# Order of stores, rows of maxima and bulk loads around the projection of an attention and mixture-of-experts layer

**Profiler page.** The page is one execution under the profiler, slowest core; times in us unless marked ns, Lnnn a source line. Parts: engine busy times, 40 slices in busy tenths (PEclk is TensorE's granted clock), DMA queues, the critical chain, the costliest instruction groups (busy, mean ns, idle before and its releaser), DMA issues.

```text
span 1619.9 us, 30595 instructions
## 1 busy us (share of the span) xinstructions
PE 1363.3 (84%) x12032; PEld 659.3 (41%) x12032; DVE 1074.9 (66%) x3162; ACT 742.6 (46%) x1204; POOL 242.9 (15%) x294
## 2 busy tenths in 40 slices
PE   6888589999999999999999999997930059999990
PEld 4454123333333333332333333321820059999980
DVE  4467467878777778777777787750789933333335
ACT  2333346456556556456456455565410023444444
POOL 3223100000000000000000000000400024444435
PEclk9998889999999999999999999999965579999995
DMA  6874912312212212212212200001778029989868
GB/s 184 262 228 159 260 64 50 77 57 60 68 57 62 65 57 64 63 57 64 64 57 64 64 5 6 9 8 30 237 272 276 0 84 248 252 237 261 232 167 318
DMA packets 157167, 196.35 MB, mean 121 GB/s; under 512 B 29440, under 2 KB 117504, under 8 KB 155936
## 3 DMA queue, kind: packets, MB, share of 16 engines
q1 hardware_dynamic: 147808, 181.81, 36.5%
q0 software_dynamic: 9216, 12.59, 3.9%
HBM read 149.75 MB, written 48.75 MB: 123 GB/s over the span
## 4 chain that ended last, share of the span: by engine, by line
PE 69%; DVE 13%; ACT 6%; DMA 4%; SPq 3%; issue 3%; POOL 2%; ACTq 0%; POOLq 0%; DVEq 0%
PE banks L1329 14%; PE banks L1318 13%; PE banks L1276 13%; PE banks L1503 12%; PE banks L1290 5%; ACT probs L749 5%; PE banks L1518 3%; DVE dump L923 3%; DVE top_i L1063 2%; DVE top_v L1060 2%; DVE logits L1067 2%; PE banks L1436 2%; PE banks L1250 2%; DVE mpart L927 2%; DMA q_split<-parts 1%
## 5 line engine op out<-in xcount | busy, mean ns | idle before, releaser
L749 ACT ACTIVATE probs<-banks 128x1024 f32<-128x1024 f32 (+3 forms) x640 | 538.4, 893 | 435.9 <-PE banks L1290 319.5
L923 DVE CUSTOM_DVE_ANT_0 dump<-banks,bq 128x512 f32<-128x512 f32 (+3 forms) x896 | 520.6, 630 | 143.7 <-PE banks L1318 141.6
L1318 PE MATMUL banks<-K,Q 96*128 96x512 bf16 (+3 forms) x1280 | 438.4, 353 | 40.0 <-DMA Q<-row_max 20.7
L1276 PE MATMUL banks<-Q,K 99*128 99x512 bf16 (+3 forms) x1280 | 404.3, 351 | 14.7 <-ACT probs L749 11.5
L1329 PE MATMUL banks<-probs,Vs 128*32 128x512 f32 (+3 forms) x2560 | 300.2, 541 | 0.2 <-ACT probs L749 0.2
L1318 PEld LDWEIGHTS banks<-K,Q 96*128 96x128 bf16 x1280 | 124.3, 98 | 342.9 <-DVE mpart L923 156.0
L927 DVE TENSOR_REDUCE mpart<-banks 128x1 f32<-128x512 f32 (+3 forms) x384 | 190.0, 551 | 76.8 <-PE banks L1318 76.2
L1503 PE MATMUL banks<-xgT,w 128*128 128x128 f32 x1536 | 195.4, 286 | 1.2 <-DVE xgT L1122 1.2
L1276 PEld LDWEIGHTS banks<-Q,K 99*128 99x128 bf16 x1280 | 121.7, 98 | 177.3 <-ACT probs L749 106.4
L1503 PEld LDWEIGHTS banks<-xgT,w 128*128 128x128 f32 x1536 | 186.3, 198 | 9.6 <-issue 9.6
L808 ACT ACTIVATE hid<-banks,b_c 128x128 f32<-128x128 f32 x384 | 109.4, 368 | 152.2 <-PE banks L1503 152.2
(11 more groups left out here) (138 smaller groups left out, 1072.5 us busy)
## 6 DMA issues: line engine op xcount, KB each, us to landing
w<-L_ffn_W SPq DMA_DIRECT2D x48, 1024.0 KB, 6.6
bq<-bias_wide SPq DMA_DIRECT2D x8, 2048.0 KB, 8.4
w<-L_ffn_W SPq DMA_DIRECT2D x48, 256.0 KB, 9.7
v_groups<-v_st SPq DMA_DIRECT2D x8, 1024.0 KB, 8.4
Vs<-v_groups SPq DMA_DIRECT2D x8, 1024.0 KB, 5.7
q_split<-parts SPq DMA_DIRECT2D x48, 128.0 KB
k_split<-parts SPq DMA_DIRECT2D x48, 128.0 KB
Q<-q_split SPq DMA_DIRECT2D x32, 192.0 KB, 3.0
```

Source lines behind the costliest of these rows:

```text
L749: nc.scalar.activation(probs[:, kt % 2, half, :, q0:QB], ps[:, 2 * half:2 * half + 2, q0:QB], ACT.Exp).then_inc(s["exp_done"], 1)
L923: V.tensor_tensor_reduce(out=dump[:, place, 0:width], in0=bank[:, 0:width], in1=bq_of[p][:, h, col:col + width][:, ::-1], scale=1.0, scala ...
L1276: last = mm(ps[:, h, q0:QB], lhsT=Ks[p][0:ROWS + MROWS, h, kt * P:(kt + 1) * P], rhs=Qs[p][0:ROWS + MROWS, h, qb * QB + q0:(qb + 1) * QB], ...
L1318: mm(ring_bank(g, (t, h))[:, 0:(hi - lo) * P], lhsT=Qs[p][0:ROWS, h, i * P:(i + 1) * P], rhs=Ks[p][0:ROWS, h, lo * P:hi * P], start=True, ...
```

**Starting point.**

| what | value |
|---|---|
| median of three runs | 1624.5 us (1624.14 to 1626.89) |
| the profiled execution, its time | 1621.91 us |
| its span in the profile | 1619.9 us |
| TensorE busy over the span | 84% |
| VectorE, ScalarE, GpSimd busy | 66%, 46%, 15% |
| 121 to 150 us (end of the projection): TensorE busy, granted clock, DMA | 25.15 of 29 us, 0.84, 165 GB/s |
| 170 to 207 us (group 0): the same | 16.21 of 37 us, 0.74, 272 GB/s |
| 207 to 250 us (group 0): the same | 42.87 of 43 us, 0.90, 54 GB/s |
| 300 to 400 us: the same | 97.66 of 100 us, 1.00, 59 GB/s |
| loads of the experts' weights, each | 1024 KB and 256 KB |

**Task.**

```python
# x: (2, 2048, 256), 16 heads of 16
q, k, v = (heads(x @ W.T + b) for W, b in ((WQ, bQ), (WK, bK), (WV, bV)))
scores = einsum('bhqd,bhkd->bhqk', q, k) / 4 + rel_bias
attn = softmax(where(causal, scores, -inf))
x = layernorm(x + merge(einsum('bhqk,bhkd->bhqd', attn, v)) @ WO.T + bO)
vals, idx = top_k((x @ Wr.T).T, 128)            # 48 experts
h = gelu(einsum('ecd,esdm->ecsm', x[idx], W1) + b1)
y = (einsum('ecsm,esmk->ecsk', h, W2) + b2) * softmax(vals)
x = layernorm(x + scatter_add(y, idx))
```

**Change tried.** The store and the load of a unit's maxima become two functions. In the projection all stores of a tile stand first, the store of the maxima ahead of the fourth; the load of the maxima and the bulk loads for group 0 stand behind the store of the values. Of the loads for group 1 only two chunks and the bias table stay ahead of group 0; the rest are issued within group 0, behind the stores of its first two blocks of attention. The first three experts' weights are issued in the third group (g == 2). The sync engine no longer waits for the constant rows (`pads`); TensorE does, ahead of each group's first scores. GpSimd splits the maxima of the third unit before it fills the constant rows of `K1`, not after.

```diff
+            def store_rows(g, qb):
                 unit = NQB * g + qb
                 sp.wait_ge(s["m_copied"], unit + 1)
                 sp.dma_start(m_dram[bass.ds(unit, 1)].rearrange("u r t -> (u r) t"),
                              m_rows[:, :]).then_inc(s["mrow_stored"], 16)
+
+            def load_rows(g, p, qb):
+                unit = NQB * g + qb
                 sp.wait_ge(s["mrow_stored"], 16 * unit + 16)
                 sp.dma_start(Qs[p][ROWS:ROWS + MROWS, :, qb * QB:(qb + 1) * QB],
...
+            def max_rows(g, p, qb):
+                store_rows(g, qb)
+                load_rows(g, p, qb)
...
                 max_rows(g, p, 2)
                 store_att(g, hg, p, 0)
+                if g == 0:
+                    load_chunk(0, 1, 2)
+                    load_chunk(0, 1, 3)
                 store_att(g, hg, p, 1)
+                if g == 0:
+                    load_bias_k(0, 1)
+                    load_values(0, 1)
+                if g == 2:
+                    for n in range(LOW):
+                        expert_load(sp, n, n)
                 if has_two_on:
...
                 store_split(n, 0)
+                store_split(n, 1)
+                store_split(n, 2)
+                if n in (4, 6):
+                    store_rows(0, (n - 4) // 2)
+                store_split(n, 3)
+                store_values(n)
+                if n in (4, 6):
+                    load_rows(0, 0, (n - 4) // 2)
                 if 1 <= n <= 4:
                     for j in range(4):
                         sp.wait_ge(split_stored[j], 48 * n)
-                    wait(sp, s["pads"], 1)
                     load_chunk(0, 0, n - 1)
                 if n == 5:
                     for u in range(2):
                         sp.wait_ge(v_stored[u], 16 * 2)
                     load_bias_k(0, 0)
                     load_values(0, 0)
-                store_split(n, 1)
-                store_split(n, 2)
-                if n == 4:
-                    max_rows(0, 0, 0)
-                if n == 6:
-                    max_rows(0, 0, 1)
-                store_split(n, 3)
-                store_values(n)
...
-            sp.wait_ge(s["pads"], 2)
-
-            for c in range(4):
-                load_chunk(0, 1, c)
+            load_chunk(0, 1, 0)
             load_bias_q(0, 1)
-            load_bias_k(0, 1)
-            load_values(0, 1)
-            for n in range(LOW):
-                expert_load(sp, n, n)
+            load_chunk(0, 1, 1)
             phase(0, 0, 0)
...
             pool.wait_ge(s["msplit"], 8)
             pool.wait_ge(s["s3_done"], 32)
+            split_max(2)
+            pool.wait_ge(s["msplit"], 12)
...
-            pool.wait_ge(s["bias_stored"], 32)
             nc.gpsimd.memset(K1[ROWS:P, :, :].rearrange("p h t -> p (h t)"), 1.0).then_inc(s["pads"], 1)
             pool.wait_ge(s["pads"], 2)
-            for unit in range(2, NQB):
-                split_max(unit)
-            for unit in range(NQB, NQB * GROUPS):
+            for unit in range(3, NQB * GROUPS):
                 split_max(unit)
...
                         if qb == 0:
                             pe.wait_ge(group_loaded[p], 40 * (g - p) + 80)
+                            pe.wait_ge(s["pads"], p + 1)
```

More of the change, by code:

```diff
@@ L419, in store_values @@
                     v_st[:, u].rearrange("p g t h e -> p g (t h e)")).then_inc(v_stored[u], 16)
-            def max_rows(g, p, qb):
+            def store_rows(g, qb):
                 unit = NQB * g + qb
```

**Forecast.** The prediction took TensorE to set the time in the attention groups, stopping once inside group 0. Its sum was 1624.5 - 20.7 - 8 - 2 - 1 = about 1593 us, range 1583 to 1606.

**After the run.** The edit saved 2.4% of the run time.

The changed kernel took 1586.8 us (median of four runs, 1582.9 to 1589.7) where the kernel before took 1625.7 us beside it: a ratio of 0.976, 95% interval 0.9733 to 0.9786, so 38.9 us less. Its profiled execution took 1589.7 us, with a span of 1587.7 us. It is the slowest of the four, and the profiled execution before, of 1621.91 us, is faster than all four that the median before is taken from, so the two traces lie 32.2 us apart and not 38.9.

A forecast was written before the change was run, and what follows sets the result against it.

The forecast's parts named there:

- the whole stall: Group 0 of the attention, TensorE's wait before the third block's score matmul: all 20.7 us would go.
- The matmul at which the prediction saw TensorE stop: Score matmul L1318, third block of queries in group 0: needs its rows of maxima, starts at 206.93, ready near 186.2.
- When the maxima land: Group 0, third block: behind about 3.7 MB at 272 GB/s, counted from 158.6 us, the store lands near 172.5.
- the margin forecast: Group 0, third block: the maxima's load lands near 175 us, ahead of the matmul's ready time of 186.
- The clock behind the stall: TensorE in group 0 after the stall: the clock of 0.90 there gives some 1 us.
- the bulk loads moving behind the stores: Projection: with stores first, 8 of 12.1 us of ScalarE's idle time come back.
- the maxima's round trips: Projection, sync queue waiting on the first maxima with stores of the same tile behind: 2 us gained.
- the two waits before tile 6's first parts: Projection, ScalarE idle 6.74 and 5.39 us: the stores freeing its buffers were queued around bulk loads.
- The third group: Third attention group: what moves there finds the DMA at a fifth of its time and should cost nothing.
- the way to a slower kernel that the prediction named: Third group's last rows and each next tile's first store held up, together over 33 us, ending at 1630; slower 0.03.

**Why the prediction was right, and which of its terms were mis-sized.**

The prediction was 1593 us with a range of 1583 to 1606; the change measured 1586.8 us against 1625.7 us before. It took off the whole stall and was right in that; it gave the gain in the projection to the wrong one of two causes, and too little to the clock.

**The main cause.** TensorE stood still for 20.7 us in group 0 because a 12 KB store of row maxima stood behind some 10 MB of loads that nothing needed yet, in the one queue of the sync engine. With only what follows the projection changed the kernel took 1600.5 us against 1624.0, 23.5 us less, and the wait was gone. The prediction took off the whole 20.7 us, and this step held: the changed kernel has no such wait. With only the first three experts' weights taken from ahead of the store, the wait fell to 10.7 us, so the weights made about half of it. The rest is the loads for group 1 and their late start: the sync engine waited 7.0 us for GpSimd to fill constant rows before it issued them. The change also drops that wait and moves the fill behind the split of the maxima, but the stall goes without this: with both put back in the changed kernel, no wait for the maxima came back. Whether it would have shortened the stall by itself was not run. The matmul at which the prediction saw TensorE stop is one for the maxima of a later step, the first in order behind the wait for the rows; the scores that need the rows start 0.4 us behind it (207.33 us), so nothing hangs on this.

That the bytes ahead of a small store set its landing is seen on the store itself. It allowed its load after 13.6 us when the 6512 KB for group 1 had been issued in the 15.5 us ahead of it (182.97 to 196.52 us, in the run with only the weights moved), after 8.4 us behind the 3584 KB that stay ahead of it in the changed kernel (159.85 to 168.21 us), and after 1.4 us when no load had been issued for 16.9 us (220.57 to 221.95 us, also in the changed kernel):

```profile
203.62 0.38 SPq L398 DMA_DIRECT2D bq<-bias_wide  x1
...
220.57 0.33 SPq L424 DMA_DIRECT2D row_max<-m_rows  x1
221.95 0.72 SPq L430 DMA_DIRECT2D Q<-row_max  x1
```

The Trainium skill, DMA: Bandwidth & Descriptors, section "Queues, rings and completion order", says that the sync engine's DMAs use one row of rings and that each DMA engine takes their descriptors in ring order. The traces agree, with the 13.6, 8.4 and 1.4 us.

**When the maxima land.** The prediction had the store landing 13.9 us after the projection's last landing, by 3.7 MB at 272 GB/s. In the changed kernel it took 17.0 us from the first load for group 1 (151.25) to the load of the rows (168.21), as the DMA moved 236 GB/s up to 160 us and 202 GB/s after, and not 272. The loads had also begun 7 us earlier than the 158.6 us that the prediction counted from. So the load went out 11.3 us ahead of the third block's first exponential (179.48), about the margin forecast, and still 5.3 us ahead when GpSimd's fill was put back in front.

**The clock behind the stall: mis-sized.** The prediction gave 1 us for the slower clock behind the stall, which was less than its own row bears: 0.90 over 42.87 us of busy time is up to 4.3 us. From the last exponential of block 2 to the issue of block 3's store it was 68.7 us before and 44.8 after; the difference of 23.9 less the stall of 20.7 leaves 3.2 us. In the kernel before, the granted clock over the two stretches behind the stall, and the stretch after that (start and end, length, PE busy, PEld busy, DVE busy, ACT busy, POOL busy, clock, DMA share, GB/s), was:

```profile
207.00:210.00 3.00, 3.00 (x8) 0.97 (x8) 1.67 (x3) 1.02 (x1) 0.00 (x0) 0.50 0.00 0
210.00:232.00 22.00, 21.96 (x158) 6.95 (x156) 17.73 (x41) 11.82 (x13) 0.00 (x0) 0.88 0.03 7
232.00:254.00 22.00, 20.99 (x206) 7.18 (x203) 16.88 (x60) 11.95 (x16) 1.66 (x8) 1.00 0.29 98
```

and in the changed kernel, where the third block begins without a stall:

```profile
176.00:200.00 24.00, 23.49 (x212) 7.66 (x204) 20.01 (x49) 14.04 (x17) 0.00 (x0) 1.00 0.31 87
```

After 20.7 us of standing still TensorE came back at 1.2 GHz, half its clock, though busy all the time: the granted clock is 0.50 from 207 to 215 us, 0.83 in the next microsecond and 1.00 from 216 to 232 us. The Trainium skill, TensorE: Matmul & The Clock Gate, section "What's actually happening", has a gate that passes half or all of the clock's pulses by how busy the engine has been. The 0.50 behind the stall agrees.

**The projection: the step that failed is its split.** The prediction gave 8 us to the bulk loads moving behind the stores and 2 us to the maxima's round trips. The total was near: 11.1 us by times with the projection alone changed, 12.5 us between the two traces. The shares were the other way round, and the total came out near only because the two errors offset each other. With the round trip alone put back into the queue the kernel took 1594.5 us and its projection was 6.5 to 7.5 us longer, depending on which of two traces of the change's order it is held against; with the bulk loads alone put back it took 1591.9 us and was 2.5 to 3.5 us longer. Traces of one and the same order differ by up to 2.9 us, so the second is hardly clear of that. By the times alone the second is not settled, since its interval (0.9766 to 0.9823) overlaps that of the change (0.9733 to 0.9786); the first stands clear of it (0.9799 to 0.9855).

The prediction read the two waits before tile 6's first parts, 6.74 and 5.39 us, as the work of the bulk loads next to those stores, and the 4.7 us during which the queue sat in tile 4 (94.62 to 99.29 us) as a small item of its own. They are one chain. While the queue waits for the maxima to land, the fourth store of tile 4, its values, the next x load and the first stores of tile 5 stand still, then the loads come on top, and tile 6's buffers are free only when tile 5's stores have landed. With the round trip in the queue tile 6's first part waits 7.77 us for its buffer although all bulk loads stand behind the stores. Then the clock adds to it, for which the prediction had no term: TensorE stands idle for 3.70 us, is granted 0.50 of its clock behind that, and does the next four matmuls in 3.78 us, not 1.98; the kernel before took 3.78 us for them too. The second round trip, in tile 6, cost next to nothing: with both put back the lag behind the change is 7.3 us at tile 6's third part and still 7.5 at the first exponential.

**The third group.** The prediction held that the first three experts' weights, moved to the third group of attention, cost nothing. The sync queue of the changed kernel in that group (start, us, what):

```profile
424.68 0.51 SPq L342 DMA_DIRECT2D w<-L_ffn_W  x1
...
449.20 0.34 SPq L424 DMA_DIRECT2D row_max<-m_rows  x1
452.59 0.72 SPq L430 DMA_DIRECT2D Q<-row_max  x1
```

The weights go out 24.5 us ahead of the next store of maxima, and no wait of TensorE for a transfer shows from 260 to 560 us. The store of the maxima behind them allows its load after 3.4 us, as in the kernel before (3.3 us). The lead over the kernel before is 31.7 us ahead of this group's loads (432.95 against 401.24 us) and 31.7 us behind the group (496.18 against 464.46 us, the store of its last attention).

**The sum.** 20.7 + 3.2 for the stall and its clock and 12.5 for the projection, by the traces, make 36.4 us, where 31.7 were forecast and 38.9 measured. This leaves out the 4.9 us by which the profiled execution after began its first tile later. The rest lies within the spread of the changed kernel's runs, 1582.9 to 1589.7 us. That the later orders would hold up other work by more than 33 us, the way to a slower kernel that the prediction named, did not happen; the one new wait for a load is 3.3 us, within the projection, whose gain above counts it.

**What to carry to other kernels.**

Where one queue carries both small rows that an engine waits for and bulk loads for later, look at what stands ahead of the small transfer when it is issued, in bytes, and put bulk loads behind it; a load that isn't needed for hundreds of microseconds is best issued where the DMA has little to do, as the weights were here. A store followed at once by a wait for its landing blocks everything that stands behind it in that program; put the stores that free other engines' buffers between the two, and look for the cost one or two tiles later, not at the wait. A stall can be worth more than its length: the time at the lower clock behind it is to be added, here 3.2 us to 20.7.

**What the runs showed of the hardware.**

A short stop was followed by the lower clock too: behind 3.70 us of waiting, up to 116.7 us, the granted clock was 0.83 until 118.0 us and 0.50, which is 1.2 GHz, from 118.0 to 124.2 us (in the run with the round trip in the queue), though the engine was busy for all of the last 3.8 us of that.

The first tile's projection does not start alike in all executions. Its first eight matmuls took 6.75 us in the profiled execution after, and 3.70 us in the run with the maxima's round trip put back into the queue, of the same shape in the same place:

```profile
20.71 6.75 PE L1257 MATMUL banks<-xT,WT 128*128 128x512 f32 x8 [0.67 <-ACT xT L721]
```

The same matmuls with the round trip in the queue:

```profile
19.12 3.70 PE L1255 MATMUL banks<-xT,WT 128*128 128x512 f32 x8 [0.73 <-ACT xT L719]
```

A difference of 4.9 us at the first tile between the traces before and after has this origin, at least in its larger part, and nothing in the change touches it. Three of the eight traces show it, with 5.18, 5.28 and 6.75 us, and the others 3.70. The granted clock in the records is 1.00 there in the slow one too (20.7 to 27.4 us), with TensorE busy for 6.68 of 6.70 us. What decides it no run here shows.
